# Six expert tiles a layer ahead of the expert loops, and a reordered tail of the first attention

## What was changed

Each expert layer gets an object `Early`. Once five of the eight batches are scattered, it fetches six full tiles from the regions of the first three experts (two each in layers 0 and 3; one, four and one in layer 1) in the order of work, which is now the reverse of the experts' numbers. Their transposes stand in the last part of attention, their matmuls between the steps of the last routing. `bound` leaves the early tiles out of the loops, where they had been full (`complete`; a tile that had not been full stays in the loops). The regions of the early tiles are laid with padding rows first, and the later scatters wait until the early tiles have been fetched. The weights of the first three experts are loaded during attention and no longer behind it. All but six of the constant matmuls of a layer's tail go. In layer 0 the last steps of routing move into the last two steps of attention.

```diff
@@ TensorE, ahead of the loops
-        rt.count(pe, B - 2)
-        keep_busy(pe, G, PS[7], 6)
-        rt.turn(pe, B - 1)
-        rt.route(pe, B - 1)
-        keep_busy(pe, G, PS[7], 2)
-        rt.count(pe, B - 1)
-        keep_busy(pe, G, PS[7], 6)
+        if GLU:
...
+        else:
+            if not first:
+                rt.count(pe, B - 2)
+            early.up(pe, 0, 1)
+            early.up(pe, 1, 0)
+            early.up(pe, 1, 1)
+            early.down(pe, 0, 0)
+            rt.turn(pe, B - 1)
+            early.down(pe, 0, 1)
+            rt.route(pe, B - 1)
+            early.up(pe, 2, 0)
+            early.up(pe, 2, 1)
+            rt.count(pe, B - 1)
+            early.down(pe, 1, 0)
+            early.down(pe, 1, 1)
+            for k in range(3, early.T):
+                for part in range(2):
+                    early.up(pe, k, part)
+                early.down(pe, k - 1, 0)
+                early.down(pe, k - 1, 1)
+        early.down(pe, early.T - 1, 0)
+        early.down(pe, early.T - 1, 1)
         pe.wait_ge(rt.bounds_ready, 1)
...
-            keep_busy(pe, G, PS[7], 28 if p else 24 if GLU else 18)
+            keep_busy(pe, G, PS[7], 28 if p else 6)
@@ TensorE, end of the attentions of layers 1 and 3
         values(4 * B - 2)
         count_chosen(B - 3)
+        early.turn(pe, 0, ps_x)
         values(4 * B - 1)
+        early.turn(pe, 1, ps_s[0])
+        early.turn(pe, 2, ps_s[1])
+        pe.wait_ge(early.xT_ready, 1)
         turn_routed(B - 2)
         turn_outputs(B - 1, 0)
         turn_outputs(B - 1, 1)
         route(B - 2)
-        keep_busy(pe, G, ps_s[0], 1)
         turn_enc(B - 1)
-        keep_busy(pe, G, ps_s[0], 1)
+        early.up(pe, 0, 0)
@@ scatter of a batch (GpSimd)
+        if b == 0:
+            pool.wait_ge(self.early.padded, 16 * self.early.experts)
+        if b == EARLY_BATCHES:
+            pool.wait_ge(self.early.landed, 16 * self.early.experts)
@@ VectorE, ahead of the loops, without the gate
+            early.outputs(vector, 0)
+            rt.choose(vector, B - 1)
+            rt.place(vector, B - 1)
+            rt.bound(vector)
+            for k in range(1, early.T):
+                early.outputs(vector, k)
@@ one early tile (Early)
+    def gather(self, eng):
+        eng.wait_ge(self.rt.scattered, 16 * 4 * EARLY_BATCHES)
...
+    def up(self, pe, k, part):
...
+        for m in (0, 1) if part % 2 == 0 else (2, 3):
+            for c in range(DC):
+                ins = pe.matmul(bank[:, m * R:(m + 1) * R], self.up_w[q][i][:, c, m * P:(m + 1) * P],
+                                self.xT[:, k, c, :], start=c == 0, stop=c == DC - 1)
...
+    def down(self, pe, k, part):
...
+        for m in (0, 1) if part == 0 else (2, 3):
+            ins = pe.matmul(self.ps_y[k % 2][:, 0:D], self.hT[:, k % 2, m, :], self.down_w[q][:, m, :],
+                            start=m == 0, stop=m == HC - 1)
@@ scatter of the early results (GpSimd)
+        for k in range(self.T):
+            pool.wait_ge(self.y_ready, k + 1)
+            if self.summed:
+                if k == 0:
+                    pool.wait_ge(laid, 16 * B)
+                after(pool, self.stored, 16 * k)
+            pool.indirect_dma_start(away[:, :], bass.IndirectOffsetOnAxis(self.to[:, k:k + 1], 0),
+                                    self.rows[:, k, 0:width], None,
+                                    compute_op=ALU.add if self.summed else ALU.bypass).then_inc(self.stored, 16)
```

More of the change, by code:

```diff
@@ L34 @@
 CAPACITY = 512
+ORDER = tuple(reversed(range(E)))
 CONST = {}
@@ L156, in after, with mha_block @@
         eng.wait_ge(sem, count)
-def mha_block(nc, G, ctx, sems, took, layer, ctx_t, rt, incoming=None, laid=None):
+def mha_block(nc, G, ctx, sems, took, layer, ctx_t, rt, early, incoming=None, laid=None):
     HEADS, DH = 16, D // 16
@@ L236, in sync_program @@
                 incoming.load(sync, b)
+            if b == 4:
+                early.lay_pads(sync)
+            if b >= 3 and b - 3 < early.kept:
+                early.load(sync, b - 3)
+            if b == 6:
+                early.load_biases(sync)
             if laid and b >= 3:
@@ L239, in sync_program @@
         if laid:
-            for b in range(B - 3, B):
-                lay(sync, b)
+            lay(sync, B - 3)
+        early.gather(sync)
+        if laid:
+            lay(sync, B - 2)
+            lay(sync, B - 1)
     def normalize(eng, b):
@@ L351, in scalar_program @@
         outputs(4 * B - 2)
+        early.turned(act, 0, ps_x)
         outputs(4 * B - 1)
         rt.turned(act, B - 2)
+        early.turned(act, 1, ps_s[0])
+        early.turned(act, 2, ps_s[1])
         enc_turned(B - 1)
@@ L471, in vector_program @@
                 rt.place(vector, b - 3)
+                if b - 3 == EARLY_BATCHES - 1:
+                    rt.keep_counts(vector)
+            if s == 3 and b == 1:
+                early.make_pads(vector)
             if s == 6 and b >= 2:
@@ L485, in vector_program @@
         rt.normalize(vector, B - 2)
+        rt.complete(vector)
         encode(B - 1, 0)
@@ L488, in vector_program @@
         rt.choose(vector, B - 2)
+        early.mark(vector)
         add(B - 1)
@@ L717, with __init__ @@
 class Dispatch:
-    def __init__(self, nc, G, ctx, sems, name, layer, joint, capacity=None):
+    def __init__(self, nc, G, ctx, sems, name, layer, joint, early, capacity=None):
         sb = lambda n, shape, dt=F32: ctx.enter_context(nc.sbuf_tensor(name + n, shape, dt))
         sem = lambda n: sems(name + n)
-        self.G, self.joint, self.capacity = G, joint, capacity
+        self.G, self.joint, self.capacity, self.early = G, joint, capacity, early
         self.W = 1 if joint else 2
@@ L768, in begin @@
             vector.tensor_copy(self.running[:, k, :], self.G.const("region"))
+            vector.tensor_copy(self.start[:, k, :], self.G.const("region"))
+        self.chain(vector, vector.memset(self.most[:, :], 0.0))
+        for p, n in enumerate(self.early.tiles):
+            vector.memset(self.most[:, p:p + 1], float(n))
         vector.tensor_copy(self.before[:, :], self.G.const("before"))
@@ L940, in bound @@
         chain(vector.tensor_tensor(first, first, tiles, ALU.subtract))
-        chain(vector.scalar_tensor_tensor(out=tiles, in0=region, scalar=1.0 / R, in1=first, op0=ALU.mult, op1=ALU.subtract))
+        chain(vector.scalar_tensor_tensor(out=tiles, in0=start, scalar=1.0 / R, in1=first, op0=ALU.mult, op1=ALU.subtract))
         vector.tensor_copy(self.bounds[:, :, 1, :], tiles).then_inc(self.bounds_ready, 1)
@@ L961, in __init__, with moe_block @@
         self.marked, self.staged = s("marked"), s("staged")
-def moe_block(nc, G, ctx, sems, took, name, rt, weights, biases, affine=None, laid=None, leaving=None):
+def moe_block(nc, G, ctx, sems, took, name, rt, early, weights, biases, affine=None, laid=None, leaving=None, first=False):
     GLU, BOOST, SUMMED = biases is None, affine is not None, laid is not None
@@ L1044, in fetch @@
             sync.dma_start(slot(j)[:, 0:width[p]], rows).then_inc(at.x_landed, 16)
[L1046 to L1050, removed]
         if BOOST:
@@ L1063, in tiles @@
                     if p:
+                        sync.wait_ge(early.stored, early.all_stored)
                         all_stored(sync, passes[0], count)
@@ L1081, in sync_program, with load_biases @@
         sync.sem_inc(went_on, 1)
+    def load_biases(eng):
+        if biases is not None:
+            eng.dma_start(b1[:, :, :].rearrange("p e c -> p (e c)"), biases[0]).then_inc(biases_landed, 16)
+            eng.dma_start(b2[:, :, :].rearrange("p e d -> p (e d)"), biases[1]).then_inc(biases_landed, 16)
     def add_beta(pool, b):
@@ L1091, in gpsimd_program @@
                 pool.dma_start(G.yout[at_row:at_row + R, :], G.consts[:, 0:D]).then_inc(at.stored[k], 16)
-        rt.root(pool, B - 1)
-        rt.scatter(pool, B - 2)
+        if not first:
+            rt.root(pool, B - 1)
+            rt.scatter(pool, B - 2)
         rt.scatter(pool, B - 1)
+        early.scatter(pool, laid)
         if BOOST:
@@ L1100, in gpsimd_program @@
         pool.wait_ge(rt.bounds_ready, 1)
+        pool.wait_ge(early.stored, early.all_stored)
         for p, at in enumerate(passes):
@@ L1126, in scalar_program @@
     def scalar_program(act):
-        rt.turned(act, B - 1)
-        if BOOST or SUMMED:
-            rt.weigh(act, B - 1)
+        if GLU:
+            act.preload_act_table_set("sigmoid_and_others")
+            early.gates(act, 0)
+            rt.turned(act, B - 1)
+            early.gates(act, 1)
+            act.preload_act_table_set("natural_log_exp_and_others")
+            rt.weigh(act, B - 1)
+            act.preload_act_table_set("sigmoid_and_others")
+            for k in range(2, early.T):
+                early.gates(act, k)
+        else:
+            act.wait_ge(biases_landed, 32)
+            early.relu(act, 0)
+            rt.turned(act, B - 1)
+            early.relu(act, 1)
```

(187 more changed lines are left out.)

211 lines of the change are left out of this document (185 added, 26 removed).

## What the kernel has to compute

```python
h = layernorm(x)
logits = h @ Wg + bg                       # 8 experts, D = 256, H = 512
top2 = the two best experts of each token, weighted by a softmax
# layer 0:  y_e = relu(h @ W1[e] + b1[e]) @ W2[e] + b2[e]
#           x   = sum of the two weighted y_e
# layer 1:  the second expert works on what the first one has changed
# layer 3:  y_e = (sigmoid(h @ V[e]) * (h @ W[e])) @ Wout[e], at most 512 rows an expert
```

## Baseline

| | |
|---|---|
| time, median of three runs | 1374.96 us |
| span of the profiled execution | 1380.3 us |
| TensorE busy (PE) | 1257.4 us, 91% |
| VectorE busy (DVE) | 851.7 us, 62% |
| ScalarE busy (ACT) | 479.9 us, 35% |
| GpSimd busy (POOL) | 446.6 us, 32% |
| matmuls of constants (L150), whole span | 114.7 us, 430 records |
| up matmuls of the loops (L1351) | 258.5 us, 2144 records |
| down matmuls of the loops (L1360) | 199.4 us, 832 records |

### Profiler output for the unedited kernel

How to read it: one execution, slowest core, us unless ns; L and a number is a source line. 1 busy time by engine, 2 the same in 40 slices (tenths; PEclk the granted TensorE clock), 3 DMA queues, 4 the chain that set the end, 5 groups by cost and what they waited for, 6 DMA issues and landing times. The chain is left out here.

```text
span 1380.3 us, 31670 instructions
## 1 busy us (share of the span) xinstructions
PE 1257.4 (91%) x9966; PEld 1012.3 (73%) x9966; DVE 851.7 (62%) x2819; ACT 479.9 (35%) x1123; POOL 446.6 (32%) x421
## 2 busy tenths in 40 slices
PE   4899799998899998899999899998899998899995
PEld 3677689996566665799878677776566665799994
DVE  5788534444577776544465489864566776455663
ACT  3555211112555654011111235544556554111110
POOL 1145612222134342622222155631224433222231
PEclk9999899998999999999999899999999999999997
DMA  9201234422011400365553400000001011645533
GB/s 308 75 18 37 91 101 141 140 69 81 24 47 41 166 33 17 102 207 180 175 181 124 134 13 4 1 1 24 9 23 42 33 45 60 208 107 145 140 48 87
DMA packets 87557, 120.08 MB, mean 87 GB/s; under 512 B 11248, under 2 KB 64752, under 8 KB 87152
## 3 DMA queue, kind: packets, MB, share of 16 engines
q1 hardware_dynamic: 48656, 55.20, 13.0%
q10 hardware_dynamic: 25632, 34.85, 7.9%
q0 software_dynamic: 13152, 28.54, 7.3%
HBM read 82.53 MB, written 38.13 MB: 87 GB/s over the span
## 5 line engine op out<-in xcount | busy, mean ns | idle before, releaser
L1351 PEld LDWEIGHTS bank<-f_xT,f_up 128*128 128x128 f32 x2144 | 253.6, 192 | 14.2 <-issue 7.1
L1351 PE MATMUL bank<-f_xT,f_up 128*128 128x128 f32 x2144 | 258.5, 276 | 2.8 <-DVE f_xT L1227 2.1
L417 DVE TENSOR_REDUCE mha_nmax<-bank 128x2 f32<-128x512 f32 x256 | 170.3, 687 | 120.1 <-PE bank L560 96.5
L1360 PE MATMUL bank<-f_down,f_hT 128*128 128x256 f32 x832 | 199.4, 381 | 5.7 <-DVE f_hT L1268 2.8
L310 ACT ACTIVATE l_took<-bank 128x512 f32<-128x512 f32 x256 | 139.0, 598 | 132.0 <-PE bank L568 132.0
L560 PE MATMUL bank<-l_took,mha_q 32*128 32x256 f32 x1024 | 149.1, 409 | 33.3 <-DVE mha_nmax L417 22.4
L1360 PEld LDWEIGHTS bank<-f_down,f_hT 128*128 128x128 f32 x832 | 149.4, 190 | 25.6 <-DVE f_hT L1268 4.8
L1116 POOL DMA_INDIRECT yout<-f_y,f_to x66 | 81.0, 1228 | 244.4 <-DVE f_y L1304 107.3
L568 PE MATMUL bank<-l_took 32*128 32x256 f32 x1024 | 146.6, 409 | 0.7 <-ACT l_took L310 0.7
L560 PEld LDWEIGHTS bank<-l_took,mha_q 32*128 32x128 f32 x1024 | 91.3, 188 | 73.9 <-DVE mha_nmax L417 45.5
L1167 ACT ACTIVATE f_hT<-bank,f_b 128x128 f32<-128x128 f32 x148 | 46.4, 364 | 277.5 <-PE bank L1351 277.5
(11 more groups left out here) (290 smaller groups left out, 2261.6 us busy)
## 6 DMA issues: line engine op xcount, KB each, us to landing
l_took<-rows SPq DMA_DIRECT2D x91, 132.0 KB, 2.1
f_up<-in_W ACTq DMA_DIRECT2D x23, 512.0 KB, 4.8
f_down<-in_W ACTq DMA_DIRECT2D x18, 512.0 KB, 5.6
l_took<-rows SPq DMA_DIRECT2D x21, 264.0 KB
f_up<-in_W SPq DMA_DIRECT2D x9, 512.0 KB, 7.7
ring<-yout SPq DMA_DIRECT2D x8, 512.0 KB, 3.9
mha_ctxT<-in_ctxT SPq DMA_DIRECT2D x16, 256.0 KB, 2.9
f_down<-in_W SPq DMA_DIRECT2D x6, 512.0 KB, 9.3
```

Source lines behind the costliest of these rows:

```text
L417: vector.tensor_reduce(nmax[:, p, :, at], ps_s[n % 2][:, :].rearrange("p (k s) -> p k s", s=S), AX.X, ALU.min).then_inc(max_ready, 1)
L1351: ins = pe.matmul(into, up[q][i][:, c, m * P:(m + 1) * P], xT[:, c, :], start=c == 0, stop=c == DC - 1)
L1360: ins = pe.matmul(ps_y[:, 0:D], hT[:, m, :], down[q][:, m, :], start=m == 0, stop=m == HC - 1)
```

## Forecast, written ahead of the run

The last batch's routing chain through the fetch was taken to set the pace where the change acts, with fillers on it. 1375 - 48 (fillers) - 5 (idle, clock) + 8 (added work, queueing, fetch) = 1330 us, range 1312 to 1350.

## Measured

Faster: a run takes 1.5% less time than it did.

The changed kernel takes 1352.88 us (median of four runs, 1349.82 to 1359.06) against 1375.32 us; the ratio is 0.9851 (95% interval 0.9817 to 0.9885). It is faster by 22 us, half of the 45 us forecast, and above the forecast range.

The account below looks back on a forecast made before the run.

Parts of the forecast that it names:

- its 5 and 8 us: Whole kernel: perhaps 5 us gained from idle chain time and half clock; some 8 us lost to added work and queueing.
- Saved is the fillers, 48 us: Three stretches between attention and first expert matmul: removing constant matmuls saves 15.7, 15.2 and 17.1 us, 48 us in all.
- The loops run six tiles fewer: Expert loops: six tiles a layer move to where fillers stood, so each layer's loops run six tiles fewer.
- A fetch that six fillers may not cover: Ahead of the loops: the six fillers left per layer may not cover the fetch; part of some 8 us lost.
- term of 8 us: Three layers: pads, gather and marking in attention, routing steps queued behind tile pieces, and an uncovered fetch cost some 8 us.
- Some 5 us: Routing chain: idle time between links fills and the half-clock stretch may shrink, for perhaps 5 us together.
- The way to the other side: Early tiles delay routing, second layer's shorter loops await weights: 20 us lost per layer, about 1382 us; slower by over 1%: 0.03.

## Looking back

### Why the prediction was right about the direction and wrong about the size

**Main cause.** The time fell by 22 us because 16 full expert tiles left the loops and ran while the last routing went its way. The loops became 68.0 us shorter in the two profiles, and the stages ahead of them only 37.6 us longer. It fell by half of the 45 us forecast because of two faults of the change: two of the 18 early tiles were not full and ran twice, with an odd tile count behind one of them, and the loops' first fetch was tied to VectorE's last early output. With other experts first, so that all 18 are full, the kernel took 1338.54 us; with the loops' semaphores raised ahead of the early outputs it took 1343.59 us; with both 1329.66 us, against 1352.88 us for the change and 1330 us forecast. That the last figure meets the forecast so closely is in part luck: that sum had no term for the tail, and its 5 and 8 us were rough guesses.

**"Saved is the fillers, 48 us": near in size, wrong in its reason.** The forecast put the tiles where the constant matmuls stood, but it priced the gain as the removal of these matmuls, as they stood in the chain of waits. Cutting the same 88 of them from the kernel before, without early tiles, gave 1378.91 us, ratio 1.0031: no gain. The fronts stayed as long (27.3, 24.0 and 24.7 us against 27.9, 23.6 and 24.7), because the path there is routing, scatter and fetch: in the kernel before, SyncE's last wait ahead of the first fetch, 4.7, 2.8 and 6.4 us, was for the routed rows to land. Here a filler in the chain of waits only said what TensorE was doing when the fetch landed. What real work can gain there is the length of the wait: without the fillers TensorE was idle for 16.1, 14.6 and 15.4 us in the three fronts, 46.1 us in all. The size came out near because the fillers covered most of that time.

**"The loops run six tiles fewer": wrong in two layers, and the first step that failed.** They ran six, five and five fewer. Expert 5 had 19 rows after five batches in the second layer, and expert 6 had 208, one full tile and not two, in the last. The change keeps such a tile in the loop, and the forecast did not price that. It cost 3.3 us in the second layer and 5.9 us in the last, read from two kernels that both raise the semaphores early and differ in whether all 18 tiles are full.

**The tail: missing from the sum.** Five tiles fewer left 25 in the last loop. Scatters go in pairs, so a tile of zeros was scattered behind the last real one, and the stretch behind the last loop went from 16.7 to 20.9 us. With 24 tiles it was 16.4 us. In those two kernels the tail differs by 4.8 us; with the tiles that is 14.0 us, and the kernel with all 18 full alone was 14.3 us faster than the change.

**"A fetch that six fillers may not cover", in a term of 8 us for three layers: the second step that failed; the right place, another reason, too small.** The fetch was not slow, it was sent late: SyncE waited 6.0, 6.5 and 17.2 us for VectorE to raise a semaphore that stood behind the early outputs in its program. Raising it earlier gave 9.3 us. The waits are not their prices: that edit made the three fronts 1.1, 5.9 and 1.4 us shorter, and the longest wait gave little, as TensorE, with the wait gone, was still busy for 36.0 of the 37.4 us of that front. In the second layer the late rows also met GpSimd's additions, and TensorE lost 5.47 us in one wait; but the two passes behind became 5.0 us longer with the early fetch, so these profiles do not trace all of the 9.3 us to the fronts.

**Clock.** Some 5 us were hoped for from less time at half clock. In the first and last layer's front the granted clock rose from 0.82 and 0.93 to 1.00, but at the end of the first attention it fell to 0.58 in the 5 us from 150, in which TensorE was busy for 1.49 us. At the end of the second layer's front it fell too, behind that wait of 5.47 us (stretch, length, busy time of TensorE, its weight loads, VectorE, ScalarE and GpSimd, granted clock, DMA share, GB/s):

```profile
165.00:170.00 5.00, 5.00 (x39) 4.38 (x37) 3.11 (x15) 2.49 (x9) 2.75 (x3) 1.00 0.07 27
...
575.00:580.00 5.00, 0.43 (x2) 0.03 (x1) 2.62 (x1) 0.00 (x0) 5.00 (x5) 0.75 0.27 81
580.00:585.00 5.00, 3.58 (x15) 3.19 (x16) 1.62 (x5) 0.63 (x2) 0.69 (x1) 0.50 0.12 28
```

The first line is the changed kernel in the first layer's front, full of early tiles; the others are the end of the second layer's. At 0.50, that is 1.2 of 2.4 GHz, the first tile's 16 up matmuls took 3.79 us; in the run without that wait they took 2.05 us.

**The way to the other side** (the early tiles hold up the routing, and short loops wait for weights) came at most in the first layer. The last bounds (the tile counts without which no loop can begin) were written 12.1 and 13.7 us behind the last output projection in the second and the last expert layer, and 13.0 and 12.0 us before, so the routing chain was held up by under 2 us there. In the first layer they came at 175.3 us from the start, and at 169.4 us before; its attention was 12.1 us longer, and TensorE waited 3.8 us of that for the rows of the early tiles. The forecast had the gather in its term of 8 us. That weights held up the loops does not show: TensorE waited 2.9 us in all ahead of the loops' up matmuls, 2.1 us of it for VectorE's copies; before it was 2.8 us.

**Open.** The reordered tail of the first attention and the earlier loads of the weights were not run by themselves, so how much of the 12.1 us is loss is not known. Putting other experts first also changed the order in which weights come. In the attention stage of the second layer VectorE makes the padding rows, and TensorE's longest wait for its maxima grew from 1.3 to 3.1 us (over the whole span its waits for these maxima grew from 22.4 to 27.8 us); that was not taken apart either.

### What to carry to other kernels

Price work that moves into a wait by the length of that wait, and take the wait from what ends it (here the landing of a fetch), not from the fillers that occupy the engine. When work is put ahead of a loop, look at what the loop's first steps on every engine stood in front of: a semaphore raised at the loop's head now comes after all of the new work. The length of such a wait is not yet a gain: 17.2 us of it were worth 1.4 us of a front in which TensorE was busy anyway. Where tiles are taken ahead on a guess about data, count on the data how many are full, and whether the count that is left suits loops that go in pairs.

### What the runs showed of the hardware

VectorE's copy of 128 x 256 float32 values, 0.28 us in the loops, took 3.47 us when it met GpSimd's five additions of 128 x 512, and 4.83 us in the run with the earlier fetch. The kernel before had the same collision at the same place, later in the train and so shorter: 1.97 us. Each addition takes 1.26 us; all three copies began after the first addition had begun and ended within 0.2 us of the end of the last, so each waited for the rest of the train. The Trainium skill ("SBUF — State Buffer", section "Who interferes with whom") says that VectorE's and GpSimd's shared port pair is "an exclusive lock" and that a copy can ask for it. The traces agree with that in kind, by 0.28 us against 3.47 us.

Removing 88 constant matmuls took the granted clock of the fronts from 0.82, 0.86 and 0.93 to 0.62, 0.64 and 0.65, and the kernel lost only 4 us of 1375: in these fronts, which waited for routing and DMA, the lower clock cost little.
